# A decoder layer on one core: self-attention's scores as full-precision strip matmuls, with K projected into four row strips

### What does this kernel compute?

```python
q = (hidden_states @ q_w.T + q_b).reshape(b, s, H, HEAD_DIM)     # 16 heads of 16
k = hidden_states @ k_w.T + k_b                                  # one head of 16, shared by all
v = hidden_states @ v_w.T + v_b
scores = jnp.einsum('bqhd,bkd->bhqk', q, k) / HEAD_DIM ** 0.5
scores = jnp.where(causal, -jnp.inf, scores)
attn = softmax(scores)
out = jnp.einsum('bhqk,bkd->bqhd', attn, v).reshape(b, s, H * HEAD_DIM)
return out @ o_w.T + o_b
```

### What does the change do?

The split into float32r halves goes. Q stays float32 and lies in four row strips of 32 partitions: strip i holds in its first 16 rows four heads (two come straight from the projection, two lie in rows 16 to 31 and are moved up by a DMA per strip). K's weights are copied to all four strips, so that one projection writes K four times, and a bias of 1.0 makes row 16 of each strip a row of ones. The first scores of a block become four mask matmuls and 16 float32 matmuls of 16 rows, four heads of each strip; the second scores become four float32 matmuls of 17 rows by 512 columns, one for each strip, where Q's row 16 carries the negated maximum. Both scores lie in four PSUM banks each, so the maximum is two reductions of 1024 elements. The steps are written out with no hardware loop, and run from c = -7 to 17; the layernorm is 7 blocks ahead, the projection 4, the first scores 2. `turn_x` and the output projection move from bank `mid` to banks of `s2`. GpSimd's step begins with the two `affine_select`s.

```diff
-            for r in range(3):
-                nc.vector.tensor_copy(g["wkT"][:, :, 32 * r:32 * r + 32].rearrange("p k (q d) -> p k q d", q=2),
...
+            for k in range(KC):
+                nc.vector.tensor_copy(g["wkT"][:, k, :].rearrange("p (i z) -> p i z", i=4)[:, :, 0:HD_A],
+                                      small[:, 0, k, 0:HD_A].unsqueeze(1).broadcast_to([P, 4, HD_A])).then_inc(wT_out, 1)
...
+        @block.sync
+            for c in range(FIRST, LAST + 1):
+                b = c + 1
+                if there(b):
+                    sp.wait_ge(mT_out, b + 1)
+                    sp.dma_start(qa[HD_A:P:32, b % SL], mT[:, b % 2, :]).then_inc(mrow_in[b % 2], 16)
+                b = c + 4
+                if there(b):
+                    sp.wait_ge(qkv_out, b + 1)
+                    for i in range(4):
+                        sp.dma_start(qa[32 * i:32 * i + HD_A, b % SL, 2:4, :], qa[32 * i + HD_A:32 * i + 32, b % SL, 0:2, :]).then_inc(stack_in[b % SL], 16)
+        @block.gpsimd
+            for c in range(FIRST, LAST + 1):
+                for u in range(2):
+                    if there(c):
+                        pool.wait_ge(exp_done, 2 * c + u + 1)
...
+                        nc.gpsimd.affine_select(out=pt[:, c % 2, u], in_=pt[:, c % 2, u], compare_op=ALU.is_ge, fill=0.0, base=0,
+                                                pattern=[[0, 8], [1, P]], channel_multiplier=-1).then_inc(causal_done, 1)
...
+        @block.vector
+                    nc.vector.tensor_reduce(mx[:, h % 2, 0:8], s2[:, 0].rearrange("p a (n k) -> p (a n) k", n=4), AX.X, ALU.max).then_inc(max_done, 1)
+                    nc.vector.tensor_reduce(mx[:, h % 2, 8:16], s1[:].rearrange("p a (n k) -> p (a n) k", n=4), AX.X, ALU.max).then_inc(max_done, 1)
+                b = c - 2
+                if there(b):
+                    dve.wait_ge(out_done, b + 1)
+                    dve.wait_ge(ob_added, b + 1)
+                    nc.vector.tensor_tensor(x[:, b, :], s2[:, 1, 1, D:2 * D], x[:, b, :], ALU.add).then_inc(x_added, 1)
...
+        @block.tensor
+            def shifted(b):
+                pe.wait_ge(mrow_in[b % 2], 16 * (b // 2 + 1))
+                pe.wait_ge(max_done, 2 * upto(b + 1) - 1)
+                need(pe, exp_done, 2 * b)
+                pe.wait_ge(xnT_done, upto(b + 4))
+                need(pe, oT_done, b - 2)
+                need(pe, x_added, b - 2)
+                for i in range(4):
+                    rows = slice(32 * i, 32 * i + HD_A + 1)
+                    last = nc.tensor.matmul(second_bank(i), ka[rows, b % SL, :], qa[rows, b % SL], start=True, stop=True)
+                last.then_inc(s2_done, 1)
+            def turn_max(b):
+                pe.wait_ge(max_done, 2 * b + 2)
+                nc.tensor.matmul(s1[:, 0, 0:P], mx[:, b % 2, :], g["nident"][:], start=True, stop=True).then_inc(mT_done, 1)
+            def scores(b, c):
+                pe.wait_ge(stack_in[b % SL], 16 * 4 * (b // SL + 1))
+                if there(c):
+                    pe.wait_ge(exp_done, 2 * c + 1)
+                for i in range(4):
+                    if i == 2:
+                        need(pe, max_done, 2 * b)
+                        need(pe, mT_out, b)
+                    nc.tensor.matmul(first_bank(i), g["identb"][:], g["mask_q"][:], start=True, stop=False)
+                for n in range(4):
+                    for i in range(4):
+                        rows = slice(32 * i, 32 * i + HD_A)
+                        last = nc.tensor.matmul(first_bank(i)[:, P * n:P * n + P], qa[rows, b % SL, n, :], ka[rows, b % SL, :], start=False, stop=(n == 3))
+                last.then_inc(s1_done, 1)
+            for c in range(FIRST, LAST + 1):
+                shifted(c)
+                turn_max(c + 1)
+                values(c - 1)
+                scores(c + 2, c)
...
```

More of the change, by code:

```diff
@@ L68, in need, with by_strip @@
     eng.wait_ge(sem, value)
[L71 to L93, removed]
+def by_strip(row):
+    return row.rearrange("p (k i y d) -> p y k i d", k=2, i=4, y=2)
 def prepare(nc, io, g, tmp):
@@ L311, in self_attention @@
[L311 to L328, removed]
@@ L329, in self_attention @@
[L329 to L344 removed]
+    SL, VS = 4, 8
+    trig, wide, rope = g["trig"], g["wide"], g["rope"]
@@ L414, in step @@
+                b = c + 6
+                if there(b):
                     pool.wait_ge(xn_done, b + 1)
                     nc.gpsimd.tensor_tensor(x[:, b, :], x[:, b, :], g["ob"][:, 0, :], ALU.add).then_inc(ob_added, 1)
-            steps(pool, step, -LN_AHEAD, 1, 2, NB)
         @block.vector
         def _(dve):
-            for s in range(SLOTS):
-                last = nc.vector.tensor_copy(ks[MROW:P, s], of_pair[MROW:P].unsqueeze(2).broadcast_to([P - MROW, 2, P]))
-            last.then_inc(init, 1)
@@ L424, in _ @@
[L424 to L442 removed]
+            nc.vector.memset(mx[:], 0.0)
@@ new lines, in turn_max, with values @@
+            def turn_max(b):
+                if not there(b):
+                    return
+                pe.wait_ge(max_done, 2 * b + 2)
+                nc.tensor.matmul(s1[:, 0, 0:P], mx[:, b % 2, :], g["nident"][:], start=True, stop=True).then_inc(mT_done, 1)
+            def values(b):
+                if not there(b):
+                    return
+                pe.wait_ge(causal_done, 2 * b + 2)
+                need(pe, o_normed, b)
+                for half in range(2):
+                    for n in range(4):
+                        last = nc.tensor.matmul(acc[VW * n:VW * n + VW, 2 * P * half:2 * P * half + 2 * P], v[:, b % VS, :],
+                                                pt[:, b % 2, n // 2, 4 * (n % 2) + 2 * half:4 * (n % 2) + 2 * half + 2, :], start=True, stop=True)
+                last.then_inc(pv_done, 1)
@@ L658, in step @@
-                scores(2)
-                if done:
-                    pe.wait_ge(oT_done, b0 + 1)
-                    for k in range(KC):
-                        last = nc.tensor.matmul(mid[:, 0:D], oT[:, sl0 % 2, k, :], g["woT"][:, k, :], start=(k == 0), stop=(k == KC - 1))
-                    last.then_inc(out_done, 1)
-                if c != -2:
-                    turn_x()
-                scores(3)
-                values(0)
-                values(1)
-                if c != -2:
-                    project()
@@ L672, in _ @@
-            steps(pe, step, -LN_AHEAD, 1, 2, NB)
+                b = c - 2
+                if there(b):
+                    pe.wait_ge(oT_done, b + 1)
+                    for k in range(KC):
+                        last = nc.tensor.matmul(s2[:, 1, 1, D:2 * D], oT[:, b % 2, k, :], g["woT"][:, k, :], start=(k == 0), stop=(k == KC - 1))
+                    last.then_inc(out_done, 1)
+                b = c + 4
+                if there(b):
+                    pe.wait_ge(xnT_done, b + 1)
+                    need(pe, qkv_out, b)
+                    for m in range(2):
+                        for k in range(KC):
+                            nc.tensor.matmul(mid[:, P * m:P * m + P], g["wqT"][:, k, P * m:P * m + P], xnT[:, b % 2, k, :],
+                                             start=(k == 0), stop=(k == KC - 1))
+                    for k in range(KC):
+                        nc.tensor.matmul(mid[:, 2 * P:3 * P], g["wkT"][:, k, :], xnT[:, b % 2, k, :], start=(k == 0), stop=(k == KC - 1))
+                    for k in range(KC):
+                        last = nc.tensor.matmul(mid[:, 3 * P:3 * P + HD_A], xnT[:, b % 2, k, :], g["wvT"][:, k, :], start=(k == 0), stop=(k == KC - 1))
+                    last.then_inc(proj_done, 1)
```

419 lines of the change are left out of this document (151 added, 268 removed).

### What does the profiler show before the change?

One profiled execution on the slowest core, in us unless ns is written; L12 is line 12 of the kernel. 1 busy time (PEld: TensorE's weight loads), 2 busy tenths in 40 slices (PEclk: granted clock), 3 DMA queues, 4 the chain that ended last, 5 costly groups with the idle time before them and its releaser, 6 DMA issues. The chain is left out here.

```text
span 840.7 us, 17941 instructions
## 1 busy us (share of the span) xinstructions
PE 706.3 (84%) x6319; PEld 550.8 (66%) x6319; DVE 449.6 (53%) x1023; ACT 302.8 (36%) x675; POOL 391.9 (47%) x496
## 2 busy tenths in 40 slices
PE   3877787887368999999987588948999999999985
PEld 2855666664257888878875256835777777777774
DVE  5376665663334466656551788973222222222798
ACT  0324343443102444454452363312333333333431
POOL 3346554563422122122200475354777777776653
PEclk9969999999655799999996699987999999999998
DMA  6111111110011111111100598001333333332941
GB/s 178 38 39 41 33 37 30 39 46 16 7 31 26 26 27 30 34 34 28 27 16 2 179 235 204 1 26 57 101 101 105 104 103 105 101 102 88 308 162 37
DMA packets 60803, 61.01 MB, mean 73 GB/s; under 512 B 8194, under 2 KB 55028, under 8 KB 60724
## 3 DMA queue, kind: packets, MB, share of 16 engines
q1 hardware_dynamic: 52436, 38.42, 17.3%
q0 software_dynamic: 7584, 20.72, 7.6%
q10 hardware_dynamic: 704, 0.79, 0.3%
HBM read 34.34 MB, written 14.55 MB: 58 GB/s over the span
## 5 line engine op out<-in xcount | busy, mean ns | idle before, releaser
L1585 PE MATMUL s<-wx,routed_out 128*128 x316 | 109.2, 469 | 1.1 <-ACT routed_out L1288 1.1
L1456 DVE TENSOR_TENSOR routed_out<-s,routed_out 128x176 f32<-128x176 f32 x79 | 27.0, 341 | 142.0 <-ACT routed_out L1293 142.0
L1220 POOL DMA_INDIRECT slot_rows<-stage,dest x79 | 78.2, 990 | 35.2 <-issue 19.8
L843 ACT ACTIVATE b_pt<-s 128x1024 f32<-128x1024 f32 x64 | 63.5, 1020 | 81.1 <-PE s L895 81.1
L1186 POOL DMA_INDIRECT routed_in<-normed_rows,token x79 | 77.9, 986 | 31.0 <-issue 19.7
L1604 PE MATMUL last<-wx,routed_out 88*128 x316 | 81.5, 380 | 0.7 <-DVE routed_out L1461 0.6
L824 DVE TENSOR_REDUCE b_mx<-s 128x8 f32<-128x1024 f32 x32 | 39.2, 1224 | 79.2 <-PE s L934 79.2
L439 DVE TENSOR_REDUCE mx<-s 128x4 f32<-128x512 f32 x64 | 43.9, 686 | 57.7 <-PE s L570 57.0
L1585 PEld LDWEIGHTS s<-wx,routed_out 128*128 128x128 f32 x316 | 54.8, 193 | 19.1 <-issue 2.5
L782 POOL TENSOR_TENSOR b_rot<-b_by_cos,b_by_sin 128x256 f32<-128x256 f32 x16 | 12.4, 775 | 99.3 <-DVE b_by_cos L811 91.2
L1604 PEld LDWEIGHTS last<-wx,routed_out 88*128 88x128 f32 x316 | 53.7, 190 | 5.7 <-issue 1.4
(11 more groups left out here) (273 smaller groups left out, 1700.9 us busy)
## 6 DMA issues: line engine op xcount, KB each, us to landing
wx<-slot_rows SPq DMA_DIRECT2D x16, 512.0 KB, 9.1
qs<-qhi SPq DMA_DIRECT2D x64, 64.0 KB, 2.5
b_qk<-b_rot SPq DMA_DIRECT2D x128, 32.0 KB
wx<-in_w_gate SPq DMA_DIRECT2D x4, 528.0 KB
wx<-in_w_up SPq DMA_DIRECT2D x4, 528.0 KB
wx<-in_w_down SPq DMA_DIRECT2D x4, 528.0 KB
x_sb<-in_x SPq DMA_DIRECT2D x4, 512.0 KB, 7.1
qs<-qlo SPq DMA_DIRECT2D x32, 64.0 KB, 2.5
```

Of the source, the lines that this page charges most:

```text
L843: nc.scalar.activation(pt[:, c % 2, u].rearrange("p h q -> p (h q)"), s2[:, u].rearrange("p a n -> p (a n)"), ACT.Exp, scale=HD_B ** -0.5) ...
L1220: nc.gpsimd.indirect_dma_start(out=slot_rows[:, :], out_offset=bass.IndirectOffsetOnAxis(ap=dest[:, n:n + 1].bitcast(U32), axis=0), in_=ys ...
L1585: last = nc.tensor.matmul(s2[:, n % 2, 0, 0:2 * FE], xT[:, n % 2, P * k:P * k + P], wx[:, bass.ds(e, 1), 2 * FE * k:2 * FE * k + 2 * FE].r ...
```

### How long did it take before?

| | us |
|---|---|
| three runs | 835.55, 841.25, 840.25 |
| median | 840.25 |
| the profiled execution | 842.49 |
| its span, first to last instruction | 840.7 |
| mean granted TensorE clock, as a share of 2.4 GHz | 0.908 |

### Did it help?

Run time went down by 3.3%.

The changed kernel takes **811.41 us**, the median of four runs (811.04 to 811.85); before, with one more run beside it, 839.55 (835.55 to 841.25). The ratio is 0.967, 95% interval 0.964 to 0.971. 811 was predicted. The profiled execution took 811.59 with a span of 809.8, at a mean clock of 0.910 (before 0.908).

A forecast was written before the change was run, and what follows sets the result against it. The K split, held during GpSimd's masking, was taken to bound the self-attention step. Steps of 8.4 us make the stage 31.0 us shorter; with 1.0 lost behind the last copy, net -30.0: 811 us, range 797 to 833.

The forecast's parts named there:

- The bound: Self-attention step of 10.87 us: K split held while GpSimd masks, delaying the addition to `x`; TensorE waits 2.93 us.
- The step: New self-attention step: TensorE's parts sum to 8.16 us, with 0.25 of idle added, taken as 8.4 us.
- the 0.25 of idle: TensorE idle added to each new self-attention step, after the cross-attention's 0.41 us in a step.
- The change of mode: TensorE switching between strips and whole rows: 0.2 us each, six times a step instead of two, held in the sum.
- The covers: Self-attention work hidden behind TensorE: exponential with 0.2 us to spare, VectorE 0.6, SyncE 2.3, GpSimd's masks done by 4.9.
- The normalizing `tensor_scalar`: VectorE instruction in the self-attention step: may be held by GpSimd's masks as the K split was, 2.4 us at most.
- Putting them first in the step costs nothing here: GpSimd's two selects of 1.09 us, begun at 2.3: done by 4.9, needed at 9.9, so no cost.
- The stage: Self-attention: 15 intervals take 118.8 us instead of 149.8, 1.0 more behind the last copy, 0 ahead; ends near 188.
- rival D: Cross-attention's low-clock stretch ends sooner or later: up to 12 us either way; chance 0.68 together with the forecast.
- A: Self-attention: a chain through another engine sets the step, 9.4 us; total 826, from 820 to 833; chance 0.18.
- B: Self-attention: strips keep the clock low, a step takes 16.4 us; six such steps give 859; chance 0.07.
- C: Second scores: four strips don't overlap at 512 columns, 3.6 us instead of 1.1; total 849, 838 to 855; chance 0.05.

The follow-up runs named there:

- both edits, wait ahead of the selects: Kernel before with its hardware loop written out and GpSimd's wait for the K split ahead of both selects: 811.98 us, ratio 0.977.

### Why was the prediction right, point by point?

*The bound.* Right in its mechanism, and shown: the split was held by the selects, and TensorE's wait fell with it. But the step of 10.87 was read as the step, and only four splits of the kernel before were that long; in most of its steps the split took 1.56 and the wait 1.8, and four steps ran at a clock of 0.85. At 1.6 us more of busy TensorE each, these four are some 6.4 of the 34.9 us that the intervals gained (an estimate from the windows); over all 15 intervals the mean clock was 0.94 and is now 1.00. The sum doesn't suffer by it, since it starts from the 149.8 us as measured, but it took this gain in without naming it.

The Trainium skill, SBUF — State Buffer, SBUF: two separate sides, says that a VectorE instruction with two SBUF inputs and a GpSimd instruction that reads SBUF lock each other out for a whole instruction. The split has two such inputs, and the trace agrees from both sides: the split went from 0.60 to 2.54 behind two selects and to 1.56 behind one, and a select behind the split took 1.21 instead of 1.09. Which of them came first can't be read from these records: the split's recorded start lies 0.07 us ahead of that of the select that held it.

*The step.* 8.4 was said, 8.21 measured. The parts added up to 8.16, and each is within 0.07 of its row: second scores 1.07 (1.10 said), turn 0.42, values 1.00, masks 0.97 (0.90), first scores 1.10, transposes 0.27, 0.22 and 0.44, output projection 0.94 (0.90), projection 1.78 (1.80). The term that was off is the 0.25 of idle borrowed from the cross-attention: this step has none.

*The change of mode.* The 0.2 us for each change, which I read out of the earlier trace rows, was in the sum only inside differences of rows, so the sum stood. As a price it isn't borne out: fewer changes, 5 instead of 6, gave 8.27. The rule of the Trainium skill, TensorEngine Tiling (Array Packing), Key Properties, that a change of the tiling mode drains TensorE, may hold, but here it can't be seen as 0.2 us a change.

*The covers.* All four held, as TensorE waits for nothing in the step; only VectorE's was measured, 0.7. The normalizing `tensor_scalar`, which I feared might be held, took 0.40. "Putting them first in the step costs nothing here" was too little: it is what makes the new order work, since last they cost 49 us.

*The stage.* Intervals 114.9 (118.8 said), ahead of the first copy -0.3 (0 said), behind the last one 1.2 more (1.0 said). The stage's end at 184 instead of the 188 of the forecast.

*The total.* The profiled executions differ by 842.49 - 811.59 = 30.9, where 30.0 was said, because two errors cancel: the stage gained 4 us more, and 3.1 were given back later, 1.5 of them in the cross-attention, which was rival D's place, and 1.6 in the last stretch. That 811 was met to within half a microsecond is luck; the stage, with 114.9 us of intervals instead of 118.8, shows how good the sum was.

*The rivals.* A fell: TensorE is 100% busy. B fell: the clock is 1.00 over the step. C fell: the second scores take 1.07. D is real and was smaller here than its 12 us. But over the kernels of this study the cross-attention, always the same code, took from 229.1 us (both edits, wait ahead of the selects) to 240.9 (the change):

```profile
202.00:431.10 229.10, 202.08 (x3600) 167.42 (x3600) 123.33 (x187) 92.22 (x160) 44.65 (x78) 0.91 0.14 26
```

At the clock of 0.91 instead of 0.85 that old kernel, whose self-attention step is 0.6 longer, has the same total as the change. So 12 us was the right size for D, and a total alone doesn't tell what a step is worth. These are single executions: the kernel before, run again beside the experiments, took from 828.11 us (mean clock 0.925) to 846.11 (0.902), so a difference of this size needn't belong to the kernel. What decides when the clock rises in that stage stays open; it wasn't tried.

*What the change was worth.* Of the 2.66 us that a step gained, 2.05 are to be had in the old kernel by written-out steps and one wait (10.87 to 8.82). Over the 15 intervals these two edits gave 23.2 of the 34.9 us (126.5 us from the first copy of `sums` to the last). The change brings the other 0.61 of the step: the wait of 0.86 goes, while TensorE's own work grows from 7.96 to 8.21. So the strips are no cheaper for TensorE than the split halves were; they pay by what the other engines no longer do and by the order that they allow. Whether the 0.86 went with the split or with the new place of `turn_x` and of the addition to `x`, and how much of the 2.93 the new order alone would have taken away, wasn't tried.

### What carries over to other kernels?

A VectorE instruction that takes two or four times its usual length and ends with a GpSimd instruction, as the split did, may be held by it; look whether a wait that puts the two one after the other is cheaper than a rewrite. Read more than one step of a loop: here two kinds of step and two clocks stood side by side. When a stage is re-ordered, ask of each engine's step what comes ahead of the work that TensorE waits for: here the place of two selects was worth more than the whole change. With TensorE busy throughout, what it no longer had to do counted in full: leaving out the masks gave another 9 us in the stage.

### What was not expected of the hardware?

- Whether the split's second instruction got in between the two selects made 1.1 us of a step. It did in every such step of the kernel with the loop written out, and in eight of the 12 steps of the kernel before. Why not in the other four isn't settled: in the rows shown of both kinds the split starts 0.07 us ahead of the first select.
- TensorE's clock fell again and again where each step had a wait: to a mean of 0.82 over two steps with the masking last, to 0.85 in four steps of the kernel before, with waits of 1.8 to 3.2 us ahead of them. But it stood at 1.00 in the step of the earlier trace rows with its wait of 2.93, so the wait's length alone doesn't tell.
- The same cross-attention took 229.1 us in one profiled execution and 240.9 in another. TensorE's busy time differs by 14.1 us (202.08 and 216.22, at mean clocks of 0.91 and 0.85), that of every other engine by 0.2 at most.
